# Reordering the first layer of a two-layer cross-attention kernel: start of the Gram matrix, order of the loads, place of the query projections

## The chip, the cores and the metric

The kernel runs on all 8 cores of one Trainium2 chip. Each core has its own engines: PE (TensorE, matrix multiplies), DVE (VectorE), ACT (ScalarE), POOL (GpSimd) and SP (SyncE, which here only issues DMAs). Every engine runs its own list of instructions in the order written, and semaphores tie the lists together. The batch of 32 is split, 4 elements to a core, and the cores don't talk to each other. The metric is the device time of the slowest core, in microseconds (us). The kernel before takes 147.23 us (median of 3 runs, 146.97 to 147.33).

## The reference

Everything is float32. `x` and `ctx` are (32, 128, 512), the mask is (32, 1, 128, 128) and is all zeros. Layer 0 is an attention over the 512 columns of a 128 x 512 element, layer 1 a grouped-query attention over its 128 rows.

```python
# layer 0, per batch element (C=128, N=512)
energy = (w_qk @ y).T @ (w_qk @ x)              # 512 x 512
attention = softmax(energy, axis=-1)
attention = attention / (1e-07 + attention.sum(axis=0))
x_r = (w_v @ x + b_v) @ attention
x = x + relu(w_t @ (x - x_r) + b_t)
# layer 1 (32 query heads, 8 key/value heads of 16)
q, k, v = x @ Wq + bq, ctx @ Wk + bk, ctx @ Wv + bv
attn = softmax(q @ k.T / 4 + mask, axis=-1)
out = (attn @ v) @ Wo + bo + x
x = (out - mean) * rsqrt(var + 1e-06) * gamma + beta
```

## The kernel before

A core works on four batch elements, b = 0 to 3, in two units u = 0, 1 of two elements. To keep float32 accuracy PE multiplies pairs of a rounded high part and a low part: x, y, z, k, q and all weights are "split", the high part mostly by ACT (a copy with rounding), the low part by DVE or POOL (a subtraction). Three matmuls (high x high, high x low, low x high) then make one product.

Layer 0 of an element b goes through these steps. `gram` makes w_qk^T w_qk once; `fold_weights` folds w_v and w_t into one matrix once. `z_project(b)` multiplies the Gram matrix with x; `energy(b, n)`, n = 0 to 3, makes a 128 x 512 piece of the energy in a PSUM bank; DVE takes its row maximum (`energy_max`, L1248) and ACT the exponential (`exp_energy`, L945). `tva_project(b, k)` multiplies x with the folded weights, and ACT copies it out (`tva_raw`). When all four exponentials are done, DVE inverts the row sums (`row_inverse`) and POOL scales the values with them (`scale_values(b)`, L473). `attend(b, h)` is the weighted sum on PE (32 matmuls for both halves), and `layer0_out(b)` on DVE makes the layer's output x2, of which ACT and DVE or POOL make high and low parts (`x2_high`, `x2_low`).

Layer 1 then projects k and v (`k_project`, `v_project`) from the turned context, whose split parts `eth`, `etl` (made by `ctx_high`, `ctx_low`) lie in the same memory as `x2h`, `x2l`. So `x2_high(0)` may run only after `v_project(0)`. `q_project(0, g)`, g = 0 to 3, makes the queries of one unit. Then PE reads a flag (is any mask value not zero), jumps to one of two copies of the rest of the program, and goes on with `max_scores` (a first pass over the scores, for row maxima on DVE, `score_max` L1318), `max_split`, `max_turn`, `max_rows`, the true `scores`, `values`, and the output projection.

What sets the order is written out by hand: a list of calls for each engine. Two further tables fix it. `PROJECT_USES` says in which order the uses go round the four PSUM banks of the projections. A use takes the bank of the use four places before it, and `wait_bank` makes PE wait until that one is released: an energy by its exponential, a tva by ACT's copy, a z by its low part, k by `k_low`, q by `q_low`, and b (the attend results) by `layer0_out`, half by half. `ATTEND_USES` does the same for the other four banks.

POOL's list is fixed too: `split_x(1)`, `split_y(1)`, `split_x(2)`, `scale_values(0)`, `split_x(3)`, `scale_values(1)`, `split_y(2)`, `split_y(3)`. `split_x(3)` (L443 to L454) overwrites the split x of element 1 and therefore waits until all four `tva_project(1, ...)` are done. All inputs come in through DMAs that SP issues in one list. The weights of layer 0 (`w0_s`: w_qk, w_v, room for the fold, w_t turned) come in one load.

The lines that tie these together:

```python
            def split_x(b):
                ...
                wait(pool, "tva_ps", b - 2, 3)
                ...
            def x2_high(b):
                wait(act, "x2_done", b)
                wait(act, "v_ps", b // 2)
```

## Time and profile before

| | |
|---|---|
| median of 3 runs | 147.23 us (146.97 to 147.33) |
| the profiled execution, its own time | 146.97 us |
| its span on the slowest core (core 3) | 145.2 us; the other cores 140.2 to 145.0 us |
| PE, DVE, ACT, POOL busy | 118.0 (81%), 98.4 (68%), 66.4 (46%), 48.7 (34%) us |
| chain that ended last, by engine | PE 53%, DVE 18%, DMA 13%, issue 6%, SPq 5% |
| its largest DMA step | the load of Wo, 11% of the span |

The span runs from the first to the last instruction of the slowest core; what the time holds beyond it (1.8 us) lies around the program. All times inside the program are read on core 3 from the span's start. A busy share is an average over stages that have different limits, so it doesn't say what a stage waits for. For that the chain of waits and the timeline of each engine are read. The granted clock of a stretch is 1.00 for TensorE at 2.4 GHz and 0.50 for 1.2 GHz.

### The profile page before, as it was taken

What the parts mean: (1) busy time and instruction counts of PE and PEld (TensorE: products, weight loads), DVE (VectorE), ACT (ScalarE), POOL (GpSimd) and SP (SyncE); (2) the same over time, 40 slices, a digit from 0 to 9 for tenths busy, and PEclk for the clock granted to TensorE, in tenths of its full rate; (3) what the DMA queues carried; (4) which work ended last, traced back from release to release, by engine and by line L of the source; (5) the groups of instructions that cost most, each with busy time, mean ns of one, the idle gap of its engine ahead of it and who ended that gap; (6) DMA issues with size and microseconds to landing.
All of it is one profiled execution on the core that took longest, in us unless ns stands there. A gap on an engine that the chain in (4) does not pass through costs nothing.

```text
span 145.2 us, 2182 instructions; the slowest of 8 cores (140.2 to 145.2 us)
## 1 busy us (share of the span) xinstructions
PE 118.0 (81%) x734; PEld 93.8 (65%) x734; DVE 98.4 (68%) x211; ACT 66.4 (46%) x142; POOL 48.7 (34%) x42
## 2 busy tenths in 40 slices
PE   0229979994999289899999999999999798999600
PEld 0137958993989178699885988757886327378400
DVE  0208868889789954899894088997976950103992
ACT  4117777662199101760475629432203665942110
POOL 8900099609889600041009031100031200031630
PEclk9999999999599956999999999999559869999965
DMA  4589999960000420590000100141870023000011
GB/s 138 112 280 317 273 304 315 319 210 15 2 2 22 96 54 0 109 211 19 0 0 9 41 0 0 38 108 57 178 161 0 0 82 114 2 36 0 0 72 72
DMA packets 8237, 13.68 MB, mean 94 GB/s; under 512 B 1184, under 2 KB 4384, under 8 KB 7968
## 3 DMA queue, kind: packets, MB, share of 16 engines
q1 hardware_dynamic: 8224, 13.52, 33.1%
q8 instruction: 7, 0.11, 0.3%
q14 instruction: 6, 0.05, 0.1%
HBM read 8.27 MB, written 1.05 MB: 64 GB/s over the span
## 4 chain that ended last, share of the span: by engine, by line
PE 53%; DVE 18%; DMA 13%; issue 6%; SPq 5%; ACT 3%; ACTq 0%
DMA prob<-in_Wo 11%; PE banks L704 6%; PE banks L608 5%; PE banks L716 5%; PE banks L692 5%; PE banks L646 4%; PE banks L664 4%; PE banks L647 3%; DVE root L1390 3%; PE banks L648 3%; DVE maxima L1318 3%; DVE wq_l L1229 2%; DMA xs<-in_x 2%; PE banks L724 2%; PE banks L750 2%
## 5 line engine op out<-in xcount | busy, mean ns | idle before, releaser
L1318 DVE TENSOR_REDUCE maxima<-banks 128x4 f32<-128x512 f32 x32 | 20.2, 684 | 3.7 <-PE banks L664 3.5
L1010 ACT ACTIVATE prob<-banks 128x512 f32<-128x512 f32 x32 | 17.3, 602 | 11.1 <-PE banks L692 11.1
L507 POOL TENSOR_TENSOR atl<-at,ath 128x128 fp32r<-128x128 f32 (+1 forms) x7 | 5.5, 811 | 38.2 <-ACT ath L1033 38.2
L608 PE MATMUL banks<-ta,att 128*128 128x130 f32 x128 | 15.4, 277 | 0.0
L608 PEld LDWEIGHTS banks<-ta,att 128*128 128x128 f32 x128 | 14.7, 190 | 0.4 <-POOL ta L473 0.2
L1248 DVE TENSOR_REDUCE negmax<-banks 128x1 f32<-128x512 f32 x16 | 11.0, 691 | 3.3 <-PE banks L597 3.2
L692 PE MATMUL banks<-qstack,kstack 128*128 128x512 f32 x32 | 12.3, 464 | 1.0 <-DVE maxima L1318 1.0
L945 ACT ACTIVATE att<-banks,negmax 128x512 f32<-128x512 f32 x16 | 11.0, 689 | 2.5 <-DVE negmax L1248 2.3
L664 PE MATMUL banks<-kph,qh 32*128 32x256 f32 x64 | 8.5, 356 | 4.1 <-issue 3.3
L664 PEld LDWEIGHTS banks<-kph,qh 32*128 32x128 f32 x64 | 5.3, 206 | 8.6 <-issue 6.2
L646 PE MATMUL banks<-x2h,wq_h 128*128 128x256 f32 x32 | 10.4, 326 | 0.1
L1000 ACT ACTIVATE qh<-banks,bq_s 128x256 fp32r<-128x256 f32 x8 | 3.8, 475 | 13.7 <-PE banks L648 13.7
L647 PE MATMUL banks<-x2l,wq_h 128*128 128x256 f32 x32 | 9.8, 307 | 0.0
L648 PE MATMUL banks<-x2h,wq_l 128*128 128x256 f32 x32 | 9.7, 304 | 0.0
L473 POOL TENSOR_TENSOR ta<-ta,rowinv 128x520 f32<-128x520 f32 x4 | 4.9, 1236 | 14.1 <-ACT ta L952 13.2
L1345 DVE RECIPROCAL dinv<-banks 128x32 f32<-128x32 f32 x4 | 1.4, 358 | 11.9 <-PE banks L716 11.9
L716 PEld LDWEIGHTS banks<-cst,sides 128*128 128x128 f32 x64 | 7.6, 191 | 2.8 <-ACT sides L1016 2.5
L514 POOL TENSOR_TENSOR rows<-rows,end_b 128x512 f32<-128x512 f32 x4 | 5.1, 1277 | 11.9 <-ACT rows L1037 11.9
L704 PE MATMUL banks<-prob,v 128*32 128x512 f32 x64 | 8.8, 648 | 0.3 <-issue 0.3
L463 POOL TENSOR_TENSOR yh<-ys,one 128x512 fp32r<-128x512 f32 x3 | 3.1, 1042 | 15.6 <-DMA ys<-in_ctx 15.6
L692 PEld LDWEIGHTS banks<-qstack,kstack 128*128 128x128 f32 x32 | 5.7, 199 | 3.6 <-DVE maxima L1318 1.6
L716 PE MATMUL banks<-cst,sides 128*128 128x4 f32 x64 | 7.8, 252 | 0.0
(143 smaller groups left out, 313.0 us busy)
## 6 DMA issues: line engine op xcount, KB each, us to landing
qstack<-qh SPq DMA_DIRECT2D x12, 128.0 KB, 2.4
xs<-in_x SPq DMA_DIRECT2D x4, 256.0 KB, 6.5
ys<-in_ctx SPq DMA_DIRECT2D x4, 256.0 KB, 11.1
et<-in_ctx_turned SPq DMA_DIRECT2D x2, 512.0 KB, 11.5
x<-in_x_turned SPq DMA_DIRECT2D x2, 512.0 KB, 11.6
rows<-in_Wq SPq DMA_DIRECT2D x1, 1024.0 KB, 14.2
prob<-in_Wo SPq DMA_DIRECT2D x1, 1024.0 KB, 16.6
out_x<-rows SPq DMA_DIRECT2D x4, 256.0 KB, 3.0
```

Source lines behind the costliest of these rows:

```text
L608: last = mm(o, att[:, b % 2, n, bass.ts(2 * h + half, P)], ta[:, b % 2, n, 0:BW], start=n == 0, stop=n == KC - 1)
L646: mm(o, wq_h[:, k, g], x2h[:, k], start=k == 0, stop=False)
L647: mm(o, wq_h[:, k, g], x2l[:, k], start=False, stop=False)
L648: last = mm(o, wq_l[:, k, g], x2h[:, k], start=False, stop=k == KC - 1)
L664: last = mm(tile(name)[:, 2 * P * half:2 * P * (half + 1)], qh[r, b % 2, c // 2 * 2 + half], kph[r, b % 2], start=half == 0, stop=half == ...
L692: last = mm(tile(name), kstack[:, b % 2, 2 * p + odd], qstack[:, b % 2, p], start=True, stop=not masked)
L704: last = mm(banks[32 * p:32 * p + 32, PLAN[name][0]], v2[:, b % 2, 2 * p + odd], prob[:, 2 * p + odd], start=True, stop=True, tile_positio ...
L716: last = mm(tile(f"dn{b}")[:, c:c + HP], sides[:, odd, bass.ts(g, P)], pick, start=True, stop=True)
L945: activation(att[:, b % 2, n], tile(f"en{b}{n}"), exp_f, bias=negmax[:, b % 2, n:n + 1], accum_out=rowsum[:, b % 2, n:n + 1]).then_inc(sem ...
L1010: activation(prob[:, 2 * p + odd], tile(f"st{b}{kv}"), exp_f).then_inc(sem["prob_done"], 1)
L1248: red(negmax[:, b % 2, n:n + 1], tile(f"en{b}{n}"), AX.X, ALU.max, negate=True).then_inc(sem["negmax_done"], 1)
L1318: red(maxima[:, b % 2, 0, :, p, g:g + 2].rearrange("x o g -> x g o"), tile(f"mx{b}{t}").rearrange("x (g o s) -> x g o s", g=2, o=2), AX.X, ...
```

## The change

The work is the same, instruction for instruction, except that one load becomes two and that one copy (the high part of the k and v weights) moves from DVE to ACT. What is changed is order and place.

- The layer-0 weights come as two loads on ACT's queue, first w_qk alone (`load_gram_weights`), then the rest (`load_fold_weights`). SP's list of loads has a new order: x0, y0, constants and bias first. The gathering of the mask marks moves from SP's queue to ACT's.
- PE: `fold_weights` moves behind `z_project(0)`, the energies of element 0 ahead of `z_project(1)` and all tva; `tva_project(1, ...)` moves behind `attend(0, ...)`; `k_project(0)` ahead of `attend(1, ...)`; all four `q_project(0, ...)` stand ahead of the jump.
- ACT and DVE follow: `ctx_high(0)` and `ctx_low(0)` move behind the exponentials and maxima of element 1; `z_high(3)` moves behind `x2_high(0)`; `out_weights_high` behind `v_biased(0)`; `query_weights_low` and `set_flag` behind `z_low(3)`.
- `PROJECT_USES` follows PE's new order. POOL's list is unchanged, `ATTEND_USES` too.

```diff
 PROJECT_USES = (
-    "z0", "z1", "tva00", "tva01", "tva02", "tva03", "tva10", "tva11", "tva12", "en00", "en01", "en02", "en03",
+    "z0", "en00", "en01", "en02", "en03", "z1", "tva00", "tva01", "tva02", "tva03", "en10", "en11", "en12", "en13",
...
+    "b00", "b01", "tva10", "tva11", "tva12", "tva13", "z2", "k0", "b10", "b11", "z3", "v0", "en20", "en21",
...
             load_x(0)
+            load_y(0)
+            load_constants()
+            load_bias()
             load_x(1)
-            load_layer0_weights()
-            load_bias()
-            load_constants()
-            load_y(0)
+            load_y(1)
+            load_kv_weights()
             load_et(0)
-            load_masks()
             load_x(2)
             load_xt(0)
-            load_y(1)
-            load_xt(1)
-            load_kv_weights()
+            load_masks()
+            load_y(2)
             load_x(3)
             load_query_weights()
+            load_y(3)
+            load_xt(1)
             load_out_weights()
             load_et(1)
-            load_y(3)
-            load_y(2)
-            gather_flags()
             load_rows()
...
             q_project(0, 0)
             q_project(0, 1)
+            q_project(0, 2)
+            q_project(0, 3)
             pe.wait_ge(flag_ready, 1)
             any_mask = pe.value_load(flag_i[0:1, 0:1], min_val=0, max_val=1)
...
                 max_scores(0, 0, masked)
-                q_project(0, 2)
+                v_transpose(0)
                 max_scores(0, 1, masked)
-                q_project(0, 3)
-                v_transpose(0)
-                max_scores(0, 2, masked)
-                max_scores(0, 3, masked)
                 tva_project(2, 0)
                 tva_project(2, 1)
-                max_scores(1, 0, masked)
+                max_scores(0, 2, masked)
                 tva_project(2, 2)
                 tva_project(2, 3)
+                max_scores(0, 3, masked)
                 tva_project(3, 0)
                 tva_project(3, 1)
+                max_scores(1, 0, masked)
...
+            def load_gram_weights():
+                act.dma_start(w0_s[:, 0:W0_V], w0[:, 0:W0_V]).then_inc(w0_in, 16)
+
+            def load_fold_weights():
+                act.dma_start(w0_s[:, W0_V:W0_ALL], w0[:, W0_V:W0_ALL]).then_inc(fold_in, 16)
+
...
+            def kv_weights_high():
+                act.wait_ge(wkv_in, 16)
+                activation(wkv_h[:], stage_kv, copy_f).then_inc(wkv_high, 1)
```

Three places show what the calls become. PE's list before, from the attend of element 0 to the second z behind it (`ta` are the scaled values, `att` the exponentials, `gram_h` and `gram_l` the Gram matrix):

```order
L608 MATMUL banks<-ta,att 128x130 [waits ta_raw,tv_done]
L608 MATMUL banks<-ta,att 128x130 x7
L608 MATMUL banks<-ta,att 128x130 [waits exp_done]
L608 MATMUL banks<-ta,att 128x130 x7
L569 MATMUL banks<-xh,gram_h 128x512 [waits exp_done,x_split]
L570 MATMUL banks<-xl,gram_h 128x512
L571 MATMUL banks<-xh,gram_l 128x512
L608 MATMUL banks<-ta,att 128x130 [waits exp_done,tv_done]
L608 MATMUL banks<-ta,att 128x130 x7
L608 MATMUL banks<-ta,att 128x130 [waits pre_done]
L608 MATMUL banks<-ta,att 128x130 x7
L569 MATMUL banks<-xh,gram_h 128x512 [waits pre_done,x_split]
```

And now, from the same place, the attend of element 0 (`cb_hl`, `cw_h`, `cw_l` are the folded bias and weights of tva; the line numbers are those of the new kernel):

```order
L597 MATMUL banks<-ta,att 128x130 x7
L597 MATMUL banks<-ta,att 128x130 [waits exp_done]
L597 MATMUL banks<-ta,att 128x130 x7
L571 MATMUL banks<-cb_hl,mean 128x258 [waits exp_done]
L572 MATMUL banks<-cw_h,xh 128x258
L573 MATMUL banks<-cw_h,xl 128x258
L574 MATMUL banks<-cw_l,xh 128x258
L571 MATMUL banks<-cb_hl,mean 128x258 [waits exp_done]
L572 MATMUL banks<-cw_h,xh 128x258
L573 MATMUL banks<-cw_h,xl 128x258
L574 MATMUL banks<-cw_l,xh 128x258
L571 MATMUL banks<-cb_hl,mean 128x258 [waits pre_done]
```

The tva of element 1 stand behind the attend of element 0 now, and the third of them waits for `pre_done`, which `layer0_out(0)` sets. ACT's list before, from the output weights to the exponentials of elements 2 and 3:

```order
L1051 ACTIVATE wo_h<-prob 128x2048 [waits wo_in]
L932 ACTIVATE zh<-banks 128x512 [waits en_ps,z_ps] x2
L964 ACTIVATE kh<-banks,cst 128x256 [waits k_ps,constants_in]
L989 ACTIVATE x2h<-x 128x4x128 [waits v_ps,x2_done] x2
L972 ACTIVATE vts<-banks,cst 128x256 [waits v_ps,constants_in]
L945 ACTIVATE att,rowsum<-banks,negmax 128x512 [waits rowinv_done,b_ps,negmax_done] x8
```

And now, from the context copy to the same exponentials:

```order
L958 ACTIVATE x2h<-et 128x1024 [waits et_in0]
L953 ACTIVATE ta<-banks 128x258 [waits tva_ps] x4
L1043 ACTIVATE prob,mask_sums<-mk 128x512 [waits mask_in]
L933 ACTIVATE zh<-banks 128x512 [waits en_ps,z_ps]
L965 ACTIVATE kh<-banks,cst 128x256 [waits k_ps,constants_in]
L1052 ACTIVATE wq_h<-rows 128x2048 [waits wq_in]
L915 DMA at<-flag_col 1x128x1 [waits flag_marks]
L990 ACTIVATE x2h<-x 128x4x128 [waits v_ps,x2_done]
L933 ACTIVATE zh<-banks 128x512 [waits en_ps,z_ps]
L990 ACTIVATE x2h<-x 128x4x128 [waits v_ps,x2_done]
L973 ACTIVATE vts<-banks,cst 128x256 [waits v_ps,constants_in]
L1056 ACTIVATE wo_h<-prob 128x2048 [waits wo_in]
```

The last z (`zh`, the second one) stands behind an `x2h` copy that waits for `v_ps`, and the copy of the output weights stands right ahead of the exponentials. DVE's list before, from the z of element 2 to the maxima of elements 2 and 3:

```order
L1243 TENSOR_TENSOR zl<-banks,zh 128x512 [waits en_ps,zh_done]
L1227 TENSOR_SCALAR bq_s<-cst 128x4 [waits constants_in]
L1229 SCALAR_TENSOR_TENSOR wq_l<-rows,wq_h 128x2048 [waits wq_high]
L1262 TENSOR_SCALAR colneg<-banks 128x4 [waits b_ps]
L1264 RECIPROCAL colinv<-colneg 128x4 [waits colneg_done]
L1267 SCALAR_TENSOR_TENSOR ta<-banks,colinv,ta 128x128 [waits colinv_done]
L1267 SCALAR_TENSOR_TENSOR ta<-banks,colinv,ta 128x128 x3
L1271 SCALAR_TENSOR_TENSOR x<-ta,x 128x4x128 [waits xt_in0,pre_done]
L1243 TENSOR_TENSOR zl<-banks,zh 128x512 [waits en_ps,zh_done]
L1285 SCALAR_TENSOR_TENSOR kl<-banks,cst,kh 128x256 [waits kh_done]
L1248 TENSOR_REDUCE negmax<-banks 128x1 [waits exp_done,en_ps] x6
```

And now, from the output of element 1 to the same maxima:

```order
L1269 TENSOR_SCALAR colneg<-banks 128x4 [waits b_ps]
L1271 RECIPROCAL colinv<-colneg 128x4 [waits colneg_done]
L1274 SCALAR_TENSOR_TENSOR ta<-banks,colinv,ta 128x128 [waits colinv_done]
L1274 SCALAR_TENSOR_TENSOR ta<-banks,colinv,ta 128x128 x3
L1278 SCALAR_TENSOR_TENSOR x<-ta,x 128x4x128 [waits xt_in0,pre_done]
L1250 TENSOR_TENSOR zl<-banks,zh 128x512 [waits en_ps,zh_done]
L1234 TENSOR_SCALAR bq_s<-cst 128x4 [waits constants_in]
L1236 SCALAR_TENSOR_TENSOR wq_l<-rows,wq_h 128x2048 [waits wq_high]
L1245 TENSOR_REDUCE flag_i<-at 1x1 [waits flags_in]
L1255 TENSOR_REDUCE negmax<-banks 128x1 [waits exp_done,en_ps] x6
```

The low part of the query weights (`wq_l`) and the flag moved from ahead of `layer0_out(1)` and from behind the maxima to right ahead of them, behind the last z.

## Rows read from the trace of the kernel before

**Rows 1.** DMA issues: count, KB each, us from issue to landing.
```profile
att<-in_layer_weights SPq DMA_DIRECT2D x1, 257.0 KB, 4.5
...
cst<-in_constants SPq DMA_DIRECT2D x1, 73.5 KB, 7.1
```

**Rows 2.** Windows: busy of PE, PEld, DVE, ACT, POOL, then PEclk, DMA share, GB/s.
```profile
5.00:10.00 5.00, 0.98 (x3) 0.72 (x4) 0.58 (x2) 0.00 (x0) 2.12 (x2) 1.00 0.59 182
...
52.00:56.00 4.00, 4.00 (x19) 3.47 (x18) 2.39 (x5) 0.47 (x1) 0.00 (x0) 0.50 0.08 16
```

**Rows 3.** Timeline of PE: start, us, line, tile, count, [idle before, releaser].
```profile
9.81 0.77 PE L559 MATMUL banks<-att 128*128 128x128 f32 x2 [2.85 <-DMA cst<-in_constants]
...
11.23 0.63 PE L570 MATMUL banks<-xl,gram_h 128*128 128x512 f32 x1
11.66 0.63 PE L571 MATMUL banks<-xh,gram_l 128*128 128x512 f32 x1
...
28.44 3.73 PE L608 MATMUL banks<-ta,att 128*128 128x130 f32 x32
...
36.52 0.58 PE L616 MATMUL banks<-x2h,wkv_h 128*128 128x256 f32 x1 [2.21 <-DVE ta L1267]
...
39.25 0.63 PE L595 MATMUL banks<-zh,yh 128*128 128x512 f32 x1
...
40.28 0.39 PE L595 MATMUL banks<-zh,yh 128*128 128x512 f32 x1
...
45.08 0.28 PE L646 MATMUL banks<-x2h,wq_h 128*128 128x256 f32 x1
...
47.83 0.28 PE L648 MATMUL banks<-x2h,wq_l 128*128 128x256 f32 x1
51.36 0.79 PE L664 MATMUL banks<-kph,qh 32*128 32x256 f32 x4 [3.25 <-issue]
```

**Rows 4.** Timeline of DVE.
```profile
14.65 1.21 DVE L1280 TENSOR_TENSOR x2l<-et,x2h 128x1024 fp32r<-128x1024 f32 x1
...
17.70 2.74 DVE L1248 TENSOR_REDUCE negmax<-banks 128x1 f32<-128x512 f32 x4 [0.39 <-PE banks L597]
...
26.95 1.96 DVE L1223 TENSOR_TENSOR wkv_l<-prob,wkv_h 128x1024 fp32r<-128x1024 f32 x1
...
29.23 1.12 DVE L1267 SCALAR_TENSOR_TENSOR ta<-banks,colinv,ta 128x128 f32<-128x128 f32 x4
...
32.40 3.14 DVE L1229 SCALAR_TENSOR_TENSOR wq_l<-rows,wq_h 128x2048 fp32r<-128x2048 f32 x1
...
40.48 4.12 DVE L1248 TENSOR_REDUCE negmax<-banks 128x1 f32<-128x512 f32 x6 [1.28 <-PE banks L597]
...
52.16 1.29 DVE L1318 TENSOR_REDUCE maxima<-banks 128x4 f32<-128x512 f32 x2 [1.47 <-PE banks L664]
...
62.66 0.17 DVE L1328 TENSOR_REDUCE mrow<-maxima 128x32 fp32r<-128x32 f32 x1
```

**Rows 5.** Timeline of ACT.
```profile
11.89 1.04 ACT L957 ACTIVATE x2h<-et 128x1024 fp32r<-128x1024 f32 x1
...
25.06 0.69 ACT L945 ACTIVATE att<-banks,negmax 128x512 f32<-128x512 f32 x1
...
39.55 1.15 ACT L989 ACTIVATE x2h<-x 128x512 fp32r<-128x512 f32 x2 [4.67 <-PE banks L618]
```

**Rows 6.** Timeline of POOL.
```profile
20.60 1.04 POOL L451 TENSOR_TENSOR xh<-xs,one 128x512 fp32r<-128x512 f32 x1
21.72 1.29 POOL L454 TENSOR_TENSOR xl<-xs,xh 128x512 fp32r<-128x512 f32 x1
...
26.32 1.51 POOL L473 TENSOR_TENSOR ta<-ta,rowinv 128x520 f32<-128x520 f32 x1
```

**Rows 7.** Timeline of DVE on core 4, the fastest core.
```profile
32.49 2.29 DVE L1229 SCALAR_TENSOR_TENSOR wq_l<-rows,wq_h 128x2048 fp32r<-128x2048 f32 x1
```

**Rows 8.** Chain that ended last, in order of time: start, us, what.
```profile
12.67 16.60 DMA prob<-in_Wo
```

More of the change, by code:

```diff
@@ L333, in load_rows @@
                 sp.dma_start(end_b[:].rearrange("p r n -> p (r n)"), end_rows.partition_broadcast(P)).then_inc(rows_in, 16)
-            def gather_flags():
-                sp.wait_ge(flag_marks, 1)
-                with nc.allow_non_contiguous_dma(reason="one mark of each partition"):
-                    sp.dma_start(flag_row, flag_col[:]).then_inc(flags_in, 16)
             def stack_k(b):
@@ L555, in fold_weights @@
             def fold_weights():
[L557 removed]
+                pe.wait_ge(fold_in, 16)
                 pe.wait_ge(cst_in, 16)
@@ L758, in _ @@
             gram()
+            z_project(0)
             fold_weights()
-            z_project(0)
+            energy(0, 0)
+            energy(0, 1)
+            energy(0, 2)
+            energy(0, 3)
             z_project(1)
@@ L914, in _, with gather_flags @@
             activation = nc.scalar.activation
+            def load_gram_weights():
+                act.dma_start(w0_s[:, 0:W0_V], w0[:, 0:W0_V]).then_inc(w0_in, 16)
+            def load_fold_weights():
+                act.dma_start(w0_s[:, W0_V:W0_ALL], w0[:, W0_V:W0_ALL]).then_inc(fold_in, 16)
+            def gather_flags():
+                act.wait_ge(flag_marks, 1)
+                with nc.allow_non_contiguous_dma(reason="one mark of each partition"):
+                    act.dma_start(flag_row, flag_col[:]).then_inc(flags_in, 16)
             def warm_exp():
@@ L1055, in _ @@
             y_high(0)
+            z_high(0)
             fold_high()
-            ctx_high(0)
-            z_high(0)
+            exp_energy(0, 0)
+            exp_energy(0, 1)
+            exp_energy(0, 2)
+            exp_energy(0, 3)
             z_high(1)
-            sum_masks()
             tva_raw(0, 0)
@@ L1064, in _ @@
             tva_raw(0, 3)
+            kv_weights_high()
+            exp_energy(1, 0)
+            exp_energy(1, 1)
+            exp_energy(1, 2)
+            exp_energy(1, 3)
+            ctx_high(0)
             tva_raw(1, 0)
@@ L1400, in _ @@
             gram_split()
+            y_low(0)
             fold_copy()
-            y_low(0)
+            z_low(0)
             fold_split()
-            z_low(0)
-            z_low(1)
-            ctx_low(0)
-            selectors()
             energy_max(0, 0)
```

60 lines of the change are left out of this document (25 added, 35 removed), and 1 row of the table PROJECT_USES.

## The prediction

> **What bounds the kernel now.** I read the chain of waits first, then each engine's timeline up to the first `max_scores`, then the windows with the granted clock. The part of the program that the change touches ends with that first `max_scores`, which starts at 51.36, 3.25 us after PE's last query matmul, with "issue" as the reason [rows 3]: this is the jump, and it costs the same wherever the queries stand. Ahead of it four things set the pace. The first matmul of the fold waits until 9.81 for the constants [rows 3], issued third of the small loads and landed 7.1 us later, in a stretch where the DMAs moved only 182 GB/s [rows 1, 2]. The maxima of element 0 start at 17.70 [rows 4], and the last exponential of element 1 ends at about 25.8 (started 25.06, plus 0.69) [rows 5]. The chain goes through the load of Wo, 16.60 us from its issue, which ACT waits for ahead of z of element 2 [rows 8]. Then DVE runs the low part of the query weights, 3.14 us, ahead of the output of element 1, and PE waits 2.21 us for that output before v [rows 4, 3]. The energies of elements 2 and 3 start at 39.25, their maxima at 40.48, and the queries follow on PE without a gap: 45.08 to 47.95, 24 matmuls at 0.12 us [rows 3, 4]. Behind the jump `max_split(0)` starts at 62.66, 11.3 us after the first `max_scores` [rows 4].
>
> **The change part by part.** I follow the new order, always on core 3, with durations of the rows, to five landmarks and compare each with before.
>
> Step 1, start. The Gram weights come alone and z of element 0 goes ahead of the fold, but the energies still stand behind the fold on PE, and the fold still waits for the constants. Before, 769 KB were ahead of or within the layer-0 load, which landed at 1.64 + 4.5 = 6.1 [rows 1]; now the constants have as much ahead of them (x0, y0 and both weight loads, 769 KB) and no bias load. So they land between 6.1 and 9.7 (as before). I take 8.7, nearer to 9.7, as the slow stretch of 5 to 10 us was filled with just these small packets. From there PE needs 1.2 us for the fold (before, it starts at 9.81 and the z behind it is in its second matmul at 11.23 [rows 3]), DVE two small copies and z_low, 1.1: the first energy starts at 11.0. PE was idle, so half of its twelve matmuls run at the slow level, 0.43 apart (11.23 to 11.66 [rows 3]), half at 0.23 (twice the 0.12 of the queries), and the last ends at 15.1; one maximum (2.74/4 = 0.69 [rows 4]) and one exponential with its sum, 0.9, give 16.8. Maxima of element 0 begin near 12.6, 5 us earlier than before.
>
> The Trainium skill (Trainium Kernel Development and Optimization, Key Constraints) says that DMAs from several queues share the same 16 DMA engines and that a second queue saves only issue time. By that rule, moving two loads to ACT's queue doesn't make the constants land sooner than their bytes allow, which is what I took.
>
> Step 2, element 1. z_high 0.6, z_low 0.7, the last tva 0.5 (it waits for z_low's bank), its copy 0.4: 19.0. Then ACT copies the k and v weights, 128x1024 as in 11.89's row, 1.0 [rows 5], and DVE subtracts them, 1.2 to 2.0 (14.65 and 26.95 [rows 4]; the first without POOL, the second beside it). POOL runs `split_x(2)` there; I take 1.6: 21.6. Only then DVE reaches the maxima of element 1, whose energies have been ready since about 19.5: four maxima and an exponential end at 25.3. Before: 25.8. So 5 us of early start are down to 0.5: DVE and ACT do the weights in the gap.
>
> Step 3, elements 0 and 1 to the end of layer 0. `ctx_high` 1.04 and `ctx_low` 1.21 come next [rows 5, 4], so `layer0_out(0)` starts at 27.6, and its halves release two banks by 29.1 (0.4 us ahead of four parts of 0.28 [rows 4]). The last two tva of element 1 wait for those banks, so they end at 29.7. POOL's `split_x(3)` waits for them, 1.04 and 1.29 with a gap, 2.4 us, and stands ahead of `scale_values(1)`, 1.1 to 1.5 [rows 6]: 33.4. Before, all this was done by 27.8 (26.32 + 1.51). `attend(1)` starts at 33.4 and not at 28.44 [rows 3], takes 3.73, then z of element 3 0.7 and v 1.5: PE gets to the energies of element 2 at 39.4, as against 39.25. The wait for Wo and the 2.21 us of PE are gone, and a ring of waits (output of 0, tva of 1, POOL, attend 1) has taken their place.
>
> Step 4, to the maxima of element 2. `x2_high(0)` may run only when v is out, and `z_high(3)` now stands behind it on ACT: 0.6 + 0.6 [rows 5], z_low(3) 0.7, and behind that on DVE the low part of the query weights and the flag. The query weights took 3.14 on core 3 and 2.29 on core 4 [rows 4, 7]; I take 2.7. Flag 0.3. 39.4 + 4.9 = 44.3 against 40.48: 3.8 us later. The energies themselves don't help, since the bank of the fifth is free only after the first exponential. `out_weights_high` on ACT (1.9) ends before that.
>
> The Trainium skill (GPSIMD Engine Reference, Specifications) says that GpSimd shares its SBUF interfaces with VectorE, with contention for VectorE instructions with two SBUF inputs. The query weights' low part is one, and POOL will be in `x2_low` then; by that rule its time is the 3.14 and the sum 0.4 higher.
>
> Step 5, to the jump. The fifth energy waits for the first exponential, 44.3 + 1.5 = 45.8, PE being idle since 42.2. Before, PE's wait of 2.21 us ahead of 36.52 was followed by half speed: twelve matmuls of 256 columns in 2.73 us, until the 512-column ones came down to normal near 40.3 [rows 3]. So I count some 3.3 us at 0.43 (7.7 matmuls) and 4.3 at 0.23: the energies end at 50.1. Four q instead of two follow: 48 matmuls at 0.12, 5.8: 55.9. Plus 3.25: `max_scores` starts at 59.1, 7.7 us later. If the clock stays up, the exponentials bound it and it is 1.3 less.
>
> Step 6, behind the jump. q 2 and 3 have gone from here, where they ran at half speed (clock 0.50 from 52 to 56 [rows 2]), some 5 us. But DVE's order is unchanged: maxima of a pair (1.29 [rows 4]), then q_low. `v_transpose(0)` now stands second on PE and waits for q_low of group 0, and tva(2,1) for q_low of group 2, with the next `max_scores` behind each. PE at half speed: first pair 0.8, maxima 1.3, q_low 0.45, transpose 0.5, second pair 0.8, maxima 1.3, two q_low 0.9 (6.0); tva and third pair 1.6, tva and fourth 1.9, tva and fifth 1.4, maxima 1.3 with small gaps: `max_split(0)` at +11.9; with PE at full speed +9.9. Before +11.3, with PE still in the last tva at that time, where now it has done them and waits. These about cancel: I take 0, bounds -2.0 and +0.6. Moving the q out of the slow stretch costs 2.9 ahead of the jump and is not given back.
>
> From there the program is the same, PE being busy almost without a gap, so the delay is carried to the end. The loads hide: with the DMAs as busy as before, x2, Wq and Wo land before their users in steps 2 to 4. The mask flag is early too. Sum against the profiled execution: 146.97 + 7.7 = 154.7; against the median 147.23: 154.9.
>
> **The rivals.** (a) The ring holds but the small terms fall well: constants at 6.1 (-2.6), PE at full speed in steps 5 and 6 (-1.3, -2.0): 149 to 151.5. For it: both levels occur before after similar waits. (b) Faster. The 5 us of early start reach the energies of element 2, because `attend(1)` starts near 28.4 after all, and behind the jump PE doesn't wait for DVE, so that the 5.0 us of slow q go for 2.9: 147.2 - 2.1 - up to 3 = 142 to 146. It decides at the start of `attend(1)`: earlier than 29 and it wins. For it: the chain before holds Wo and the query weights, both off the way now. Against it: `split_x(3)` can't start before `layer0_out(0)`, three steps behind the last exponential. (c) No change, within 0.4: the ring costs 3 to 5 and the end of the program absorbs it; against it, PE has no gap there. (d) Worse: PE's two waits of about 1.7 us ahead of `attend(0)` and `attend(1)` also drop its clock, 1.5 us each: 158 to 161.
>
> **How the numbers follow.** The forecast (151.5 to 158) gets 0.60, (a) 0.14, (b) 0.11, (c) 0.03, (d) 0.12. What a measurement of this kernel can tell from no change is 0.3%, 0.4 us. Faster 0.11, same 0.03, slower 0.86. The range 149.5 to 159.5 takes in most of (a) and half of (d).
>
> **What would show it.** Step 1: first maximum of element 0 near 12.6. Step 2: last exponential of element 1 near 25. Step 3: `scale_values(1)` behind a `split_x(3)` that starts at 29 or later, and `attend(1)` near 33. Step 4: first maximum of element 2 near 44, behind the query weights. Step 5: half speed in the energies of element 3, first `max_scores` near 59. Step 6: `v_transpose(0)` waits for DVE. I am wrong if `attend(1)` starts before 29, or if `max_scores` starts before 51.4.

## The result, and the profile after

Before: 147.05 us, median of 10 runs (146.48 to 147.52). After: 159.31 us, median of 10. The ratio is 1.082 [1.077, 1.086]: the change makes the kernel 12 us slower. The sign, and the order of the places, are the forecast's. The size is not: 159.3 lies at the end of the range and outside the forecast's own 151.5 to 158. In some executions of all these kernels the four cores of one die ran at a mean granted clock near 0.80 and took some 5% longer; the ratios, spans and landmarks below leave those executions or cores out, and where too few whole executions are left no ratio is given.

The page of the changed kernel (slowest core 6, span 157.5 us): the busy line, the granted clock by slices of 3.9 us, the chain's shares, and two groups (busy us, mean ns of one, idle before them and what ended it):

```profile
PE 127.2 (81%) x734; PEld 100.3 (64%) x734; DVE 94.8 (60%) x210; ACT 67.2 (43%) x143; POOL 49.2 (31%) x42
...
PEclk9999995999995998558599999999858999977995
...
PE 55%; DVE 21%; issue 12%; ACT 6%; DMA 2%; POOL 1%; ACTq 0%; POOLq 0%; DVEq 0%
...
L1325 DVE TENSOR_REDUCE maxima<-banks 128x4 f32<-128x512 f32 x32 | 20.5, 686 | 13.7 <-PE banks L653 13.5
...
L597 PE MATMUL banks<-ta,att 128*128 128x130 f32 x128 | 18.9, 315 | 3.6 <-ACT att L946 2.1
```

The loads have left the chain, as intended (DMA 2%, before 13%). What came instead is on PE and DVE. PE is busy 9 us longer with the same 734 matmuls: it ran more of them at 1.2 GHz. DVE's maxima of the first pass over the scores (`score_max`) waited 13.7 us for PE, before 3.7; 6.1 of the 13.7 lie ahead of the first of them, across the jump, and the rest between them.

The landmarks, in us from the span's start. The medians are over the eight cores; core 3 is the one that the forecast was worked out on, core 6 is the slowest after:

| landmark | forecast | after, core 3 | after, core 6 | after, median | before, core 3 | before, median |
|---|---|---|---|---|---|---|
| first maximum of element 0 | 12.6 | 12.7 | 13.0 | 13.0 | 17.7 | 17.7 |
| `attend(1)` starts | 33.4 | 34.8 | 34.9 | 34.8 | 28.4 | 28.8 |
| first maximum of element 2 | 44.3 | 45.2 | 45.3 | 45.2 | 40.5 | 39.7 |
| first `max_scores` | 59.1 | 59.4 | 59.6 | 59.3 | 51.4 | 50.1 |
| `max_split(0)` | 59.1 + 11.3 | 72.2 | 73.6 | 73.2 | 62.7 | 61.2 |
| `attend(2)` starts | | 73.5 | 74.9 | 74.5 | 64.5 | 63.0 |
| span | | 152.9 | 157.5 | 155.4 | 145.2 | 143.4 |

In the medians 5.5 us are lost by the maxima of element 2, 3.7 more by the first `max_scores`, 2.3 more by `attend(2)`, and 0.5 behind it. The gap is not the same on all cores: the medians of cores 0 to 3 alone are 59.2 at the first `max_scores`, 74.1 at `attend(2)` and 154.2 in the span, before 51.2, 63.9 and 144.2.

The ring, on POOL, core 6 of after. It answers to [rows 6]:

```profile
31.41 1.04 POOL L440 TENSOR_TENSOR xh<-xs,one 128x512 fp32r<-128x512 f32 x1 [8.07 <-issue]
32.53 1.28 POOL L443 TENSOR_TENSOR xl<-xs,xh 128x512 fp32r<-128x512 f32 x1
33.77 1.05 POOL L462 TENSOR_TENSOR ta<-ta,rowinv 128x520 f32<-128x520 f32 x1
```

`split_x(3)` waited 8 us and `scale_values(1)` stands behind it. PE on the same core, from the attend of element 0 to the first two rounds behind the jump, the answer to [rows 3]:

```profile
23.40 5.50 PE L597 MATMUL banks<-ta,att 128*128 128x130 f32 x32 [2.11 <-ACT att L946]
...
34.88 3.84 PE L597 MATMUL banks<-ta,att 128*128 128x130 f32 x32 [1.47 <-POOL ta L462]
...
40.69 0.39 PE L584 MATMUL banks<-zh,yh 128*128 128x512 f32 x1
...
46.91 0.47 PE L584 MATMUL banks<-zh,yh 128*128 128x512 f32 x1 [2.40 <-ACT att L946]
...
48.32 0.63 PE L586 MATMUL banks<-zh,yl 128*128 128x512 f32 x1
...
59.61 0.50 PE L653 MATMUL banks<-kph,qh 32*128 32x256 f32 x4 [2.39 <-issue]
62.08 0.66 PE L623 MATMUL banks<-cst,vts 128*128 128x128 f32 x2 [1.97 <-DVE ql L1298]
62.66 0.80 PE L653 MATMUL banks<-kph,qh 32*128 32x256 f32 x4
...
66.39 0.79 PE L653 MATMUL banks<-kph,qh 32*128 32x256 f32 x4
...
69.13 0.79 PE L653 MATMUL banks<-kph,qh 32*128 32x256 f32 x4
...
71.86 0.50 PE L653 MATMUL banks<-kph,qh 32*128 32x256 f32 x4
```

Read the last rows as rounds: from 66.39 each `max_scores` comes 2.7 us behind the one before, since PE runs two tva at half speed between them. DVE on core 6, the answer to [rows 4]:

```profile
42.88 2.28 DVE L1236 SCALAR_TENSOR_TENSOR wq_l<-rows,wq_h 128x2048 fp32r<-128x2048 f32 x1
45.09 0.27 DVE L1245 TENSOR_REDUCE flag_i<-at 1x1 int32<-1x128 f32 x1
45.28 3.29 DVE L1255 TENSOR_REDUCE negmax<-banks 128x1 f32<-128x512 f32 x5
...
67.22 1.29 DVE L1325 TENSOR_REDUCE maxima<-banks 128x4 f32<-128x512 f32 x2 [1.57 <-PE banks L653]
...
69.96 1.29 DVE L1325 TENSOR_REDUCE maxima<-banks 128x4 f32<-128x512 f32 x2 [1.45 <-PE banks L653]
...
72.39 1.29 DVE L1325 TENSOR_REDUCE maxima<-banks 128x4 f32<-128x512 f32 x2 [1.15 <-PE banks L653]
73.60 0.18 DVE L1335 TENSOR_REDUCE mrow<-maxima 128x32 fp32r<-128x32 f32 x1
```

Windows of core 6 of after and then of before (busy of PE, PEld, DVE, ACT, POOL, then the granted clock, DMA share, GB/s):

```profile
60.00:70.00 10.00, 7.43 (x33) 5.60 (x31) 5.66 (x12) 3.05 (x9) 0.24 (x1) 0.58 0.46 100
70.00:80.00 10.00, 9.22 (x55) 8.45 (x56) 8.55 (x14) 1.54 (x4) 1.87 (x2) 0.74 0.02 5
```

```profile
50.00:60.00 10.00, 9.46 (x60) 8.18 (x58) 7.45 (x15) 3.15 (x10) 0.00 (x0) 0.73 0.34 73
60.00:70.00 10.00, 10.00 (x81) 8.84 (x80) 9.21 (x16) 3.14 (x8) 2.39 (x2) 1.00 0.38 83
```

Both kernels run at half speed behind the jump. Before, on core 6, PE had the slow queries to fill that stretch (9.5 of 10 us busy, 60 matmuls) and is at full speed again at 55.5, 6.1 us behind the first `max_scores`. After, the first `max_scores` still runs at full speed (0.50 us); the clock falls at 61.5, while PE waits for the transpose, and comes back only at 71.8, 12.2 us behind the first `max_scores`. PE has 7.4 us of work in the first ten, 33 matmuls. In the second ten the clock falls once more, inside `attend(2)` (from 75.2). Over the eight cores the slow stretch behind the jump lasts 3.4 to 6.8 us before (median 6.8) and 6.8 to 17.1 after (median 10.2).

### The profile page after: what moved, and what is told of

Read it like the earlier page. It is cut to its first block, busy times and chain, and to the rows that moved or that the text cites. A ratio compares the mean times of both kernels' runs of the same rounds, so it can differ in the third digit from the quotient of the medians.

```text
span 157.5 us, 2184 instructions; the slowest of 8 cores (151.9 to 157.5 us)
## 1 busy us (share of the span) xinstructions
PE 127.2 (81%) x734; PEld 100.3 (64%) x734; DVE 94.8 (60%) x210; ACT 67.2 (43%) x143; POOL 49.2 (31%) x42
## 4 chain that ended last, share of the span: by engine, by line
PE 55%; DVE 21%; issue 12%; ACT 6%; DMA 2%; POOL 1%; ACTq 0%; POOLq 0%; DVEq 0%
PE banks L597 8%; PE banks L693 5%; PE banks L705 5%; PE banks L653 4%; DVE maxima L1325 4%; PE banks L681 4%; PE banks L635 3%; ACT att L946 3%; DVE root L1397 3%; PE banks L637 2%; PE banks L636 2%; DMA att<-in_layer_weights 2%; PE banks L739 2%; PE banks L713 2%; PE banks L740 2%
## 5 line engine op out<-in xcount | busy, mean ns | idle before, releaser
L1325 DVE TENSOR_REDUCE maxima<-banks 128x4 f32<-128x512 f32 x32 | 20.5, 686 | 13.7 <-PE banks L653 13.5
L597 PE MATMUL banks<-ta,att 128*128 128x130 f32 x128 | 18.9, 315 | 3.6 <-ACT att L946 2.1
L597 PEld LDWEIGHTS banks<-ta,att 128*128 128x128 f32 x128 | 18.0, 226 | 4.4 <-POOL ta L462 4.2
L653 PE MATMUL banks<-kph,qh 32*128 32x256 f32 x64 | 9.3, 378 | 2.5 <-issue 2.4
L584 PE MATMUL banks<-zh,yh 128*128 128x512 f32 x16 | 7.9, 497 | 4.2 <-ACT att L946 2.4
L1255 DVE TENSOR_REDUCE negmax<-banks 128x1 f32<-128x512 f32 x16 | 10.2, 678 | 1.6 <-PE banks L586 1.5
L953 ACT ACTIVATE ta<-banks 128x258 f32<-128x258 f32 x16 | 6.0, 392 | 11.8 <-PE banks L574 11.5
L635 PE MATMUL banks<-x2h,wq_h 128*128 128x256 f32 x32 | 9.3, 292 | 0.1
L636 PE MATMUL banks<-x2l,wq_h 128*128 128x256 f32 x32 | 9.0, 281 | 0.0
L440 POOL TENSOR_TENSOR xh<-xs,one 128x512 fp32r<-128x512 f32 x3 | 3.5, 1181 | 17.0 <-issue 8.1
L693 PE MATMUL banks<-prob,v 128*32 128x512 f32 x64 | 8.1, 601 | 0.3 <-issue 0.3
## 6 DMA issues: line engine op xcount, KB each, us to landing
rows<-in_Wq SPq DMA_DIRECT2D x1, 1024.0 KB, 12.2
```

What stands on the lines that cost most here:

```text
L597: last = mm(o, att[:, b % 2, n, bass.ts(2 * h + half, P)], ta[:, b % 2, n, 0:BW], start=n == 0, stop=n == KC - 1)
L635: mm(o, wq_h[:, k, g], x2h[:, k], start=k == 0, stop=False)
L636: mm(o, wq_h[:, k, g], x2l[:, k], start=False, stop=False)
L653: last = mm(tile(name)[:, 2 * P * half:2 * P * (half + 1)], qh[r, b % 2, c // 2 * 2 + half], kph[r, b % 2], start=half == 0, stop=half == ...
L693: last = mm(banks[32 * p:32 * p + 32, PLAN[name][0]], v2[:, b % 2, 2 * p + odd], prob[:, 2 * p + odd], start=True, stop=True, tile_positio ...
L1255: red(negmax[:, b % 2, n:n + 1], tile(f"en{b}{n}"), AX.X, ALU.max, negate=True).then_inc(sem["negmax_done"], 1)
```

## The experiments

Each of e1 to e12 is one kernel made from the one before or the one after. "Core span" is the median over the cores left of all executions of a kernel: 155.2 for after, and 143.6, 142.6 and 142.1 for the kernel before in the batches of e1 to e4, e5 to e8 and e9 to e11 (142.9 in that of e12). Landmarks are medians over cores of the profiled execution.

| | `attend(1)` | first max. el. 2 | first `max_scores` | `attend(2)` | core span |
|---|---|---|---|---|---|
| before | 28.8 | 39.7 | 50.1 | 63.0 | 142.1 to 143.6 |
| after | 34.8 | 45.2 | 59.3 | 74.5 | 155.2 |
| e1 | 35.2 | 45.6 | 57.2 | 68.9 | 148.8 |
| e2 | 29.7 | 39.9 | 53.3 | 69.0 | 150.4 |
| e7 | 34.2 | 44.5 | 58.2 | 72.9 | 155.4 |
| e10 | 34.1 | 44.5 | 58.8 | 71.5 | 151.0 |
| e4 | 34.6 | 42.2 | 56.6 | 72.1 | 152.9 |
| e3 | 32.8 | 43.1 | 56.5 | 71.8 | 151.7 |
| e6 | 30.9 | 44.9 | 55.4 | 67.4 | 147.5 |
| e8 | 31.4 | 40.6 | 51.8 | 64.0 | 143.3 |
| e5 | 30.6 | 38.5 | 49.8 | 61.9 | 142.8 |
| e9 | 30.9 | 38.0 | 49.4 | 61.5 | 141.5 |
| e11 | 30.9 | 38.0 | 52.1 | 64.7 | 143.9 |
| e12 | 30.8 | 37.7 | 49.3 | 61.6 | 141.8 |

### The jump: e1 and e2

My first theory (A): the queries moved ahead and the new interleave behind the jump cost more together than the rest of the change. The rival (B): they cost only the 2.9 us ahead of the jump. e1 takes them back in the kernel after, e2 makes them alone in the kernel before.

```diff
             q_project(0, 1)
-            q_project(0, 2)
-            q_project(0, 3)
             pe.wait_ge(flag_ready, 1)
...
                 max_scores(0, 0, masked)
-                v_transpose(0)
+                q_project(0, 2)
                 max_scores(0, 1, masked)
+                q_project(0, 3)
+                v_transpose(0)
+                max_scores(0, 2, masked)
+                max_scores(0, 3, masked)
                 tva_project(2, 0)
```

> The changed kernel with the query projections of groups 2 and 3, and the order of the first maxima behind the jump, as in the kernel before; nothing else undone. Theory A (PE loses its 2.9 us for two projections ahead of the jump, and behind it waits for DVE at the low clock): first max_scores 2.9 us earlier than in the changed kernel, then 12.5 us instead of 15.2 to the attend of element 2, so 5.6 us less in all: ratio to the kernel before about 1.043. Theory B (my sum: only the 2.9 us, step 6 even): ratio about 1.062.

Measured: ratio to before 1.026 [1.019, 1.034], 151.4 to 152.6 us. `attend(2)` comes 5.6 us sooner than in after, as A said, but with 2.1 of it ahead of the jump and 3.5 behind it, where A had 2.9 and 2.7.

> The kernel before with only all four query projections ahead of the jump and the new order of maxima, transpose and tva behind it. Theory A: 2.9 us later at the first max_scores and 2.7 more to the attend of element 2: +5.6 us, ratio 1.038. Theory B: +2.9 us, ratio 1.020. Rival C (the slow clock behind the jump is gone in the kernel before, where PE is busier ahead of it): within 1 us of the kernel before.

Measured: two runs of 153.8 and 155.3 beside 147.4 to 148.4 of before. `attend(2)` is 6.0 later, 3.2 of it ahead of the jump and 2.8 behind. From both sides this part costs some 6 us, half of the whole loss. The time of the slowest core fell by 7 us in e1, more than `attend(2)` moved.

### What in it costs: e7 and e10

Is it that `v_transpose(0)` waits for DVE (1.97 us above), or the tva at half speed between the maxima? e7 moves only the transpose, e10 puts the maxima first and the tva behind them, both with all q ahead of the jump.

```diff
                 max_scores(0, 0, masked)
-                v_transpose(0)
                 max_scores(0, 1, masked)
+                v_transpose(0)
                 tva_project(2, 0)
```

> The changed kernel with v_transpose(0) behind the second max_scores and not ahead of it, so that PE doesn't wait for q_low(0, 0) with the second max_scores behind it. Theory A (behind the jump PE waits for DVE): first max_scores to max_split 12 to 12.5 us instead of 13.9, 1.5 us less in all, ratio about 1.072. Theory C (it is the low clock alone, and PE is the bound): no change, ratio 1.08.

A missed, and C's number came: 157.9 to 158.6 us, core span 155.4, nothing gained. `max_split(0)` comes only 1 us sooner relative to the first `max_scores` (13.0 instead of 14.0), and PE stood idle 1.94 us at the transpose all the same, because it waits for the same small copy of DVE from its new place.

```diff
                 max_scores(0, 0, masked)
-                v_transpose(0)
                 max_scores(0, 1, masked)
-                tva_project(2, 0)
-                tva_project(2, 1)
+                v_transpose(0)
                 max_scores(0, 2, masked)
-                tva_project(2, 2)
-                tva_project(2, 3)
+                tva_project(2, 0)
                 max_scores(0, 3, masked)
-                tva_project(3, 0)
-                tva_project(3, 1)
+                tva_project(2, 1)
+                tva_project(2, 2)
                 max_scores(1, 0, masked)
+                tva_project(2, 3)
+                tva_project(3, 0)
+                tva_project(3, 1)
```

> The changed kernel with all four queries still ahead of the jump, but behind it the maxima come ahead of the tva of elements 2 and 3 as far as the banks allow, and the transpose behind the second pair. Theory A2 (two tva between two pairs of maxima take PE 1.9 us at the low clock, plus 0.75 for the pair, so each round costs 2.7 us where DVE needs 1.3): max_split at 10 us behind the first max_scores instead of 13.9, the attend of element 2 at 12.5 to 13 instead of 15.2, 2 to 2.5 us less in all, ratio near 1.065. Theory C (the clock and PE's total work set the attend, whatever the order): max_split earlier, attend of element 2 still at 15, ratio 1.08.

Measured: core span 151.0, 4 us less than after. `max_split(0)` comes 9.7 us behind the first `max_scores` (after 14.0, before 11.3), `attend(2)` 12.8 behind it (after 15.3), as A2 said. DVE on core 3 of e10:

```profile
61.46 1.28 DVE L1325 TENSOR_REDUCE maxima<-banks 128x4 f32<-128x512 f32 x2
...
63.52 2.45 DVE L1325 TENSOR_REDUCE maxima<-banks 128x4 f32<-128x512 f32 x4
...
67.34 1.29 DVE L1325 TENSOR_REDUCE maxima<-banks 128x4 f32<-128x512 f32 x2 [1.36 <-PE banks L653]
68.54 0.18 DVE L1335 TENSOR_REDUCE mrow<-maxima 128x32 fp32r<-128x32 f32 x1
```

Three pairs in a row without idle time, with only `q_low` between the first and the second, and 1.36 us of waiting ahead of the last. Beside e7, which moves the transpose alone and gains nothing, this shows that the rounds of two slow tva and one pair were the costly thing, not the wait of the transpose. With the queries ahead of the jump, though, PE still has leftover tva at half speed and `attend(2)` does not gain what `max_split` does.

### Steps 3 and 4: e4, e3

e4 moves `z_high(3)` ahead of the `x2_high(0)` that waits for v, and the low part of the query weights ahead of `layer0_out(1)`.

```diff
             gather_flags()
+            z_high(3)
             x2_high(0)
-            z_high(3)
...
             k_low(0)
+            query_weights_low()
             layer0_out(1)
             z_low(3)
-            query_weights_low()
```

> The changed kernel with z_high of element 3 ahead of x2_high of element 0 on ACT, and the low part of the query weights ahead of the output of element 1 on DVE, where DVE idles 4.3 us. Theory A (step 4: these stand between v and the maxima of element 2): the first of these maxima starts near 42.4 and not 45.3, 2.5 to 3 us less in all, ratio about 1.062. Rival (the energies of element 2 then wait for something else, or the clock takes it back): under 1 us less.

Measured: ratio 1.064 [1.055, 1.074]. The first maximum of element 2 comes 3.0 us sooner, and `attend(2)` 2.4. Step 4 stands.

e3 opens the ring: the tva of element 1 go ahead of its energies on PE, their copies ahead of the k and v weights on ACT.

```diff
+            tva_project(1, 0)
+            tva_project(1, 1)
+            tva_project(1, 2)
+            tva_project(1, 3)
             energy(1, 0)
...
             attend(0, 1)
-            tva_project(1, 0)
```

> The changed kernel with the four tva of element 1 (and ACT's copies of them) ahead of the energies of element 1 again, so that POOL's split of x of element 3 no longer waits for the output of element 0. Theory A (the ring sets attend of element 1): it starts near 30.5 and not at 34.9 on core 6, and the whole is 3.5 to 4.5 us shorter, ratio about 1.055; ACT's copies stand ahead of the k and v weights and cost up to 1.6 of it. Rival (the ring is not what sets the end, the DVE steps behind it are): under 1 us.

Measured: `scale_values(1)` ends at 28.7 (after 34.8), so the ring is open, but `attend(1)` starts only 2.0 us sooner, at 32.8, not near 30.5. The maxima of element 1 have moved 2.3 us later, behind the four copies, and with them `attend(0)`, to 25.5. From there PE goes through `attend(0)`, z of element 2 and k without idle time straight into `attend(1)`, so PE's own order sets it now; on four of the six cores read `attend(0)` ran at half speed besides. `attend(2)` comes 2.7 us sooner and the core span is 3.5 us shorter, the low end of what A said of the whole.

### The start alone: e6

The new loads in the kernel before, its engines' orders unchanged.

```diff
+            load_y(0)
+            load_constants()
+            load_bias()
             load_x(1)
-            load_layer0_weights()
...
+            load_gram_weights()
+            load_fold_weights()
             warm_exp()
```

> The kernel before with only the new loads: Gram weights alone and fold weights on ACT's queue, SP's list in the new order (the gathering of the flags still on SP's). Theory A (loads bind only at the very start and at Wo): the fold starts near 7 and not at 9.8, the wait for y of element 1 goes, but ACT's wait for Wo (landing some 1.7 us later, two more loads ahead of it) gives much back: 0 to 1.5 us faster, ratio 0.99 to 1.00. Rival (the loads were the bound of the first layer): 3 us faster, ratio 0.98.

Both theories missed: 151.5 us twice, some 5 us slower than before (145.6 to 148.3). ACT on core 2:

```profile
14.37 1.06 ACT L934 ACTIVATE zh<-banks 128x512 fp32r<-128x512 f32 x2
20.50 0.63 ACT L1044 ACTIVATE prob<-mk 128x512 f32<-128x512 f32 x1 [5.06 <-DMA mk<-in_mask]
```

The mask load now stands eleventh on SP's queue instead of eighth, issued at 7.37 instead of 4.01 us, and ACT's sum over the mask, which in the order of before is ahead of the tva copies, waits 5.06 us for it. In the changed kernel `sum_masks` stands later and the mask costs nothing. PE waits in turn for the tva copies behind that sum (3.73 us on core 2), and the first maximum of element 0 comes at 25.5, before 17.7. No run moves the mask load back alone, so that it makes up all of the loss is read from these waits. The new loads need the new order of the engines. "The loads alone" is not a term of the sum.

### All undone but the start: e8

e1, e3 and e4 together:

> The changed kernel with the three single edits together: queries back behind the jump, z_high(3) and query weights ahead, tva of element 1 ahead of its energies. Theory A (they add: 5.8, 2.9 and 2.6 us at the attend of element 2): this attend starts near 63 (before 62.6), within 1 us of the kernel before, ratio 1.00. Rival (they overlap): 2 to 4 us slower than before, ratio 1.02.

Measured: `attend(2)` at 64.0, core span 143.3 (four cores only). The three apart gain 5.6 + 2.7 + 2.4 = 10.7 us at `attend(2)`, together 10.5: they add up. 1.0 us against before is left. It stands already at the first maximum of element 2 (40.6 against 39.7), and the maxima of element 1 start 1.7 us late (23.8 against 22.1).

### Versions that use the early start: e5, e9, e11, e12

e5 keeps the early start and gives every gap something of use: q as before, z of element 3 ahead, the tva of element 1 between its energies and `attend(0)`, the k and v low halves behind the maxima of element 1, the fold's split behind the first two maxima. ACT's copies of those tva go between and behind the last exponentials of element 1.

```diff
             z_low(0)
-            fold_split()
             energy_max(0, 0)
             energy_max(0, 1)
+            fold_split()
...
+            tva_project(1, 0)
+            tva_project(1, 1)
+            tva_project(1, 2)
+            tva_project(1, 3)
             attend(0, 0)
             attend(0, 1)
-            tva_project(1, 0)
...
             row_inverse(1)
+            kv_weights_low()
             ctx_low(0)
```

> A version meant to beat both: the changed kernel with (1) the queries and maxima at the jump as before, (2) z_high(3) ahead of x2_high(0) and the query weights' low part ahead of the output of element 1, (3) the tva of element 1 between its energies and the attend of element 0, (4) the low part of the k and v weights behind the maxima of element 1, the fold's split behind two maxima of element 0. Theory A (ring, weights and jump each cost what the first runs showed, and they add): attend of element 1 near 30.3 (34.9), first maximum of element 2 near 37 (45), attend of element 2 near 61 (74.5, before 62.6): 1 to 2 us faster than the kernel before, ratio about 0.99. Rival (the early start is lost again elsewhere): within 1% of the kernel before, or slower.

Measured: core span 142.8 beside 142.6 of before, so the rival's "within 1%" came and not the 1 to 2 us of A, though `attend(1)` (30.6) and `attend(2)` (61.9) came within 1 us of what A said. The exponentials of element 2 waited for ACT's copy of the output weights, and PE's fifth energy 1.33 us for the first of them. e9 moves that copy ahead of `z_high(3)`, takes the first maximum of element 2 ahead of `z_low(3)`, and puts the flag behind the maxima:

```diff
             gather_flags()
+            out_weights_high()
             z_high(3)
             x2_high(0)
             x2_high(1)
             v_biased(0)
-            out_weights_high()
...
             layer0_out(1)
+            energy_max(2, 0)
             z_low(3)
-            set_flag()
-            energy_max(2, 0)
```

> The mixed version (e5) with three more moves: ACT's high part of the output weights ahead of z_high(3), where ACT idled 1.9 us, instead of right ahead of the exponentials of element 2; DVE's first maximum of element 2 ahead of z_low(3); the flag behind the maxima of element 3. Theory A (in e5 the first exponential of element 2 waits 1.3 us for that copy, and PE's fifth energy waits for it): first max_scores near 48.8 on undisturbed cores (50.2 in e5, 50.1 in the kernel before), their median span near 141.4 (142.8 and 142.6), ratio about 0.99. Rival (another wait takes its place): as e5.

Measured: 145.6 us, median of 12; core span 141.5, as A said; ratio 0.994 [0.987, 1.0005], not told from before by this interval. e11 is e9 with all q ahead of the jump and the order of e10 behind it:

> The version of e9, but with all four queries ahead of the jump and the maxima first behind it, as in e10. If moving the queries is bad in itself (2.9 us ahead of the jump at the full clock, against about 5 behind it at the low clock, but PE then has less to do while the clock is low): attend of element 2 about 1.5 to 2.5 us later than in e9, ratio 1.00 to 1.01. If only the interleaving was bad: as e9 or up to 1 us faster.

Measured: 148.1 us, ratio 1.009 [1.002, 1.016]. With the interleave mended, the queries ahead of the jump cost 2.4 us of core span in themselves, 143.9 against 141.5: the first `max_scores` comes 2.7 us later and `attend(2)` 3.2, more than the 1.5 to 2.5 expected, so behind the jump nothing is given back. The ten us behind the jump, core 7 of e9 and then of e11:

```profile
49.00:59.00 10.00, 9.44 (x65) 8.25 (x66) 7.67 (x15) 3.61 (x11) 0.00 (x0) 0.83 0.31 68
```

```profile
51.50:61.50 10.00, 8.06 (x41) 6.43 (x42) 8.07 (x17) 3.03 (x9) 0.00 (x0) 0.57 0.45 99
```

With the queries gone from there PE is busy 8.1 us instead of 9.4, and the granted clock of the stretch is 0.57 instead of 0.83. e12 is e9 with one edit more:

```diff
             sum_masks()
+            query_weights_high()
             z_high(2)
             k_high(0)
-            query_weights_high()
```

> The version e9 with one edit more: ScalarE copies the high halves of the query weights ahead of z_high(2), where it was idle from 27.7 to 30.1 us on core 0 of e9, so the copy does not stand between the two z of elements 2 and 3 and layer0_out(1). In the chain of waits of e9 the copy (1.81 us from 31.65) and VectorE's low halves (2.50 us from 33.48) stand ahead of the Gram half. Theory A (that pair is on the path to the maxima of element 2 and to the jump): both go some 1.5 to 2 us earlier, the first max_scores comes 0.5 to 1 us sooner, ratio to the kernel before 0.985 to 0.990 (e9: 0.994). Theory B (the path goes through POOL's ring and attend(1), the weights are beside it): nothing moves, ratio 0.993 to 0.995; or the copy of 1.8 us, being now ahead of z_high(2), delays the energies of element 2 and the ratio is 1.00.

Measured: 145.35 us beside 147.25 of before, ratio 0.989 [0.985, 0.994]: 1.1% faster than the kernel before. The ratio lies in A's range, but what this one edit adds is not shown: A's sign, a first `max_scores` 0.5 to 1 us sooner, did not come (49.3 beside 49.4), the landmarks of e9 and e12 agree within 0.3 us, and the two ran in different batches. Nor is it shown how much of the 1.1% the early start gives, since no run has the other moves of e12 without it. PE on core 6 of e12, every row of 20 to 50 us with an idle time:

```profile
24.90 0.39 PE L571 MATMUL banks<-cb_hl,mean 128*128 128x258 f32 x1 [0.21 <-ACT att L946]
...
39.40 0.50 PE L584 MATMUL banks<-zh,yh 128*128 128x512 f32 x1 [0.95 <-DVE zl L1250]
...
49.43 0.50 PE L653 MATMUL banks<-kph,qh 32*128 32x256 f32 x4 [2.77 <-issue]
```

The waits of 2.11, 1.47 and 2.40 us of the changed kernel have gone. What is left in that stretch is the jump and 0.95 us for z of element 3.

## Why the prediction was right or wrong

**The landmarks of steps 1 to 5 came**, to within 1.5 us each, but some of that was luck, as terms inside the steps were wrong and cancelled. On core 3 the first `max_scores` moved by 8.0 us, forecast 7.7.

- Step 1. Constants landed at 7.5 on core 3 and 6.5 on core 6 (6.1 to 8.2 over the cores), not at the 8.7 taken. This gave almost nothing: on core 6 the first energy came at 9.54, but the maxima only at 13.02, because DVE's split of the fold took 3.6 us where it took 1.1 before (2.8 on core 3). POOL was splitting x and y beside it. I had the split's rows of before and did not ask what would run beside them in the new place.
- Step 2. The last exponential of element 1 ended at 24.6 (core 6), forecast 25.3. The 5 us of early start were indeed lost in DVE's and ACT's weight work.
- Step 3. The ring was named rightly and e3 opened it, but `split_x(3)` started at 31.4, not 29.7: PE had waited 2.11 us ahead of `attend(0)` and ran it at half speed, 5.50 us instead of 3.84, on five of eight cores (1, 3, 4, 5 and 6). That is the first half of rival (d). The second wait, 1.47 us ahead of `attend(1)`, dropped the clock on none of the cores: `attend(1)` took 3.84 us.
- Step 4. 45.3, forecast 44.3, late by the ring; its own working held. The query weights took 2.28 us, not 2.7; it was POOL's two `x2_low` beside them that grew, from 2.73 us for both before to 4.62. e4 confirms the place and the price, 2.4 to 3.0 us.
- Step 5. The wait of 2.40 us came, then the drop to half speed, as forecast; but it came after four of the twelve matmuls (the rows of 0.63 on core 6), and on cores 1 and 2 not at all in these energies. The jump took 2.4 us and not 3.25, though the forecast had it cost the same wherever the queries stand. So 0.5 us of the ring's delay was regained.

**The base was the wrong core.** Before, core 3 was one of three whose clock fell ahead of v, and it reached the first `max_scores` at 51.4 where the median is 50.1. After, seven of the eight reach it between 58.8 and 60.0, and core 2 at 57.0. So core 3 lost 8.0 us there and the median core 9.2. The kernel's time is that of its slowest core, and that was core 3 before (145.2 in the span, 152.9 after, +7.7) and is core 6 after (143.5, then 157.5, +14.0).

**Step 6 failed**, the term that I took as 0 with bounds -2.0 and +0.6. Measured in the medians: 14.0 us from the first `max_scores` to `max_split(0)`, before 11.3, where my worst case was 11.9. (The terms that I wrote down for that case add up to 12.2, not to 11.9.) Up to the third `max_scores` the sum was right: it comes 6.8 us behind the first on core 6. The two rounds behind it I had sized at 1.9 and 1.4 us; on core 6 they took 2.74 and 2.73, as two tva at half speed need 2.0 us and `max_scores` itself 0.7 more. And the clock stayed low longer than before, which I had not asked at all: on core 6 until 71.8, as shown above. On core 3 it came back at 68.7, and there the way to `max_split(0)` took 12.8 us. On cores 0, 4, 5 and 6 PE also ran part of `attend(2)` at half speed, which cost 1.7 to 1.8 us more. Undoing both edits in e1 gave 5.6 us at `attend(2)`: 2.1 ahead of the jump, which the forecast had as 2.9, and 3.5 behind it, where it had 0. e10 lays 3 to 4 of the whole to the interleave, e11 against e9 2.4 to the queries' place.

So the way from 7.7 to the measured 12.3 us is: 0.3 of core 3's own up to the first `max_scores`, 1.2 of the base, 2.3 of step 6, 0.5 behind `attend(2)`, which no run explains, and 0.3 between the median and the slowest core.

**The rivals.** (b) and (c) are out: `attend(1)` started at 34.8, and 29 was the point from which (b) decides. Of (a) one term came true in part, constants sooner than taken, and it gave nothing. (d) gave the time that was measured, 158 to 161, but mostly not for its reason: a slow `attend(0)` explains up to 1.7 us at the landmarks of steps 3 to 5, where the sum came out all the same, and what lies above the forecast is step 6 and the base.

As to the Trainium skill's rule on DMAs (Trainium Kernel Development and Optimization, Key Constraints: several queues share the same 16 engines): the 73.5 KB of constants still needed 4.5 to 6.6 us from their issue with two loads on ACT's queue beside them, so no run here speaks against it. On its rule that GpSimd and VectorE share their way to SBUF (GPSIMD Engine Reference, Specifications) the trace agrees, on either side: DVE's split of the fold went from 1.1 to 3.6 us beside POOL, and POOL's two `x2_low` from 2.73 us to 4.62 beside the query weights. My use of it, 0.4 us for the query weights, put the cost on the wrong engine.

What stays open: why the clock falls on some cores and not on others after the same wait of 2.11 to 2.14 us (cores 0, 2 and 7 ran `attend(0)` in 3.84), what lengthens the way behind `attend(2)` by 0.5 us, and what makes up the last 1.0 us between e8 and before. That thinner work of PE and a longer slow stretch go together is read from two pairs, before and after, and e9 and e11; no run changes the one alone.

## What to carry to other kernels

When work is taken out of a stretch at half speed because "it is slow there", ask what is left. Here it left PE waiting between short pieces, and the slow stretch lasted 10.2 us in the median instead of 6.8 (and 10.2 instead of 3.4 from e9 to e11). So when instructions are interleaved with waits there, size each round at the slow durations, with every piece of the round in the sum. An early start is worth only what the next fixed order lets through: here 5 us at the first maximum became nothing at `attend(1)`, and only with each copy and split moved into a gap was the kernel 1.1% faster than before. And take the sum on every core's own landmarks, not on the slowest core of before, which may be slow for a reason that the change removes.
